# Input terms of four of sixteen scan states made on TensorE, and normalisations moved to ScalarE, in a bidirectional state-space and attention/expert kernel

**Trace summary.** The page is one execution under the profiler, slowest core; times in us unless marked ns, Lnnn a source line. Parts: engine busy times, 40 slices in busy tenths (PEclk is TensorE's granted clock), DMA queues, the critical chain, the costliest instruction groups (busy, mean ns, idle before and its releaser), DMA issues. The chain is left out here.

```text
span 1824.6 us, 27919 instructions
## 1 busy us (share of the span) xinstructions
PE 1290.3 (71%) x8048; PEld 890.5 (49%) x8048; DVE 1453.4 (80%) x2426; ACT 953.7 (52%) x1520; POOL 991.6 (54%) x908
## 2 busy tenths in 40 slices
PE   3666766586568667765776617789889898989743
PEld 1444545354446454454554403345666665666643
DVE  1999999999999999999999716477668686767422
ACT  4656655664665566556655122565555555546411
POOL 1777767776777677677777542024144243432443
PEclk9877877787788778777887557899999899989886
DMA  4122202220221122022202021125365454645762
GB/s 144 42 95 94 117 0 93 116 84 16 109 93 67 49 93 116 1 92 116 93 17 93 0 60 55 51 83 171 120 182 179 139 163 138 190 126 167 213 213 59
DMA packets 114406, 184.87 MB, mean 101 GB/s; under 512 B 10384, under 2 KB 87184, under 8 KB 109968
## 3 DMA queue, kind: packets, MB, share of 16 engines
q1 hardware_dynamic: 110192, 175.15, 27.9%
q0 software_dynamic: 4096, 8.40, 1.6%
HBM read 153.03 MB, written 25.89 MB: 98 GB/s over the span
## 5 line engine op out<-in xcount | busy, mean ns | idle before, releaser
L731 POOL TENSOR_TENSOR hc<-hb,cb 128x512 f32<-128x512 f32 x512 | 653.8, 1295 | 248.2 <-DVE hb L610 213.1
L610 DVE TENSOR_TENSOR_SCAN hb<-da,dbu 128x512 f32<-128x512 f32 x512 | 599.7, 1202 | 5.6 <-DVE stats L635 4.0
L499 ACT ACTIVATE da<-dt,a_neg 128x512 f32<-128x512 f32 x512 | 351.9, 717 | 353.7 <-DVE hb L610 304.1
L331 PE MATMUL yp<-ident,hc 128*128 128x128 f32 x2048 | 357.2, 316 | 66.4 <-POOL hc L731 65.8
L331 PEld LDWEIGHTS yp<-ident,hc 128*128 128x128 f32 x2048 | 296.1, 165 | 175.9 <-POOL hc L731 96.0
L603 DVE TENSOR_TENSOR dbu<-dtu,bp 128x512 f32<-128x512 f32 x512 | 323.9, 677 | 2.7 <-PE bp L319 2.1
L1750 DVE TENSOR_REDUCE mx<-ms 128x1 f32<-128x384 f32 (+3 forms) x352 | 219.4, 638 | 129.8 <-PE ms L1333 127.9
L1623 ACT ACTIVATE pt<-scores,lift 128x512 f32<-128x512 f32 x320 | 216.7, 685 | 183.6 <-PE scores L1374 182.8
L319 PE MATMUL bp<-st,sel 96*128 96x512 bf16 x256 | 116.1, 454 | 151.3 <-DVE dbu L603 148.7
L2084 POOL DMA_INDIRECT xs_scratch<-h2n,posi x64 | 63.5, 992 | 164.8 <-issue 117.5
L285 PE MATMUL wp<-xpad,wu 128*128 128x512 f32 x256 | 135.9, 623 | 23.1 <-ACT xpad L429 15.6
(11 more groups left out here) (215 smaller groups left out, 2077.0 us busy)
## 6 DMA issues: line engine op xcount, KB each, us to landing
cb<-c_scratch SPq DMA_DIRECT2D x16, 3072.0 KB, 11.9
wt<-ffn_w_e SPq DMA_DIRECT2D x120, 384.0 KB, 4.2
cb<-c_scratch SPq DMA_DIRECT2D x16, 1024.0 KB, 4.5
q<-q_scratch SPq DMA_DIRECT2D x96, 96.0 KB
xg<-xs_scratch SPq DMA_DIRECT2D x24, 256.0 KB, 3.9
ys_scratch<-ysb SPq DMA_DIRECT2D x24, 256.0 KB, 2.3
q_scratch<-qp SPq DMA_DIRECT2D x24, 128.0 KB
k<-k_scratch SPq DMA_DIRECT2D x32, 72.0 KB
```

The lines of the kernel that those rows point to most:

```text
L331: last = nc.tensor.matmul(yp[:, c, h * P:(h + 1) * P], src[:, c * P:(c + 1) * P], ident[:, :], is_transpose=True, start=(s < 0 and h == 0 ...
L499: nc.scalar.activation(da[:, s % NDA, :], dt[:, d, h, :], ACT.Exp, scale=a_neg[:, d, h, n:n + 1]).then_inc(da_done, 1)
L610: nc.vector.tensor_tensor_scan(hb[:, s % NHB, :], da[:, s % NDA, :], dbu[:, s % 2, :], 0.0, ALU.mult, ALU.add).then_inc(scan_done, 1)
L731: nc.gpsimd.tensor_tensor(hc[:, s % NHC, :], hb[:, s % NHB, :], cb[:, d, s // 2, :], ALU.mult).then_inc(hc_done, 1)
```

**Timings so far.**

| | before |
|---|---|
| time, median of 3 | 1828.65 us (1823.2 to 1834.53) |
| profiled execution | 1826.37 us, span 1824.6 us |
| busy over the span: TensorE, VectorE, ScalarE, GpSimd | 71%, 80%, 52%, 54% |
| stretch 400 to 900 us of the span: VectorE busy | 495.25 us of 500 |
| the same stretch: TensorE, ScalarE, GpSimd busy | 344.83, 294.54, 364.02 us |
| the same stretch: granted TensorE clock | 0.79 of full speed |
| one scan on VectorE (L610), mean | 1202 ns, 258 of them in that stretch |
| one product by C on GpSimd (L731), mean | 1297 ns in that stretch |
| one 128x128 transpose of such a product (L331), mean | 312 ns in that stretch |

**Computes.**

```python
def _mamba(x, Win, convw, convb, Wx, Wdt, bdt, Alog, Dp, Wout):
    u, z = split(x @ Win.T)
    u = silu(causal_conv4(u, convw) + convb)
    dtr, Bm, Cm = split(u @ Wx.T, [8, 24])
    dt = softplus(dtr @ Wdt.T + bdt)
    A = -exp(Alog)
    def step(h, ins):
        dt_t, u_t, B_t, C_t = ins
        h = exp(dt_t[..., None] * A) * h + (dt_t * u_t)[..., None] * B_t[:, None, :]
        return h, einsum('bdn,bn->bd', h, C_t)
    y = scan(step) + u * Dp
    return (y * silu(z)) @ Wout.T

a = layernorm(x)
xn = layernorm(a) * norm_g + norm_b
r = a + mamba_f(xn) + flip(mamba_b(flip(xn)))
x1 = x + layernorm(r)
out = x1 + layernorm(ffn(layernorm(x1)))
```

**Modification.** For states 2, 4, 6 and 14 VectorE no longer multiplies dt*u by B. TensorE transposes dt*u at the start of each unit (`pe_dtt`, 8 transposes, copied to SBUF by ScalarE), ScalarE builds diagonal matrices of B's values from the identity (`act_diag`, four for each state), and TensorE multiplies the two into PSUM (`pe_fill`, four float32 matmuls for each half), from which the scan reads. The fills stand at odd and even steps of TensorE's list (3 and 6, 7 and 10, 11 and 14, 27 and 30). Each of these states drops the matmul that spreads its row of B. The two normalisations of the input and that of the result, twelve 128x128 operations for each batch, go from VectorE to ScalarE as scale and bias, with the bias made on GpSimd; the store's addition on GpSimd (`pool_x1`) moves from step 18 to 21, and the normalisation that it waits for stands at step 28 of ScalarE's list. `dt` and `dtu` lose their second buffer.

```diff
+BY_PE = (2, 4, 6, 14)
+N_PE = len(BY_PE)
+DIAG_AT = (-1, 5, 11, 20)
+
+
+def made_by_pe(n):
+
+    return n in BY_PE
+
+
+def made_by_dve(s):
+
+    return sum(1 for i in range(s) if not made_by_pe(i // NH2))
+
+
+N_DBU = made_by_dve(STEPS)
+
+
+def dbu_banks():
+
+    banks = [0]
+    for n in range(1, NS):
+        banks.append(1 - banks[-1] if made_by_pe(n - 1) else banks[-1])
+    return banks
+
+
+DBU_BANK = dbu_banks()
+
+
+def dbu_bank(d, n):
+
+    return DBU_BANK[n] ^ (d * N_PE % 2)
...
+        def pe_bt(pe, b, d):
+
+            pe.wait_ge(soft_done, count(soft_done, b, 8 * d + 8))
+            pe.wait_ge(xd_done, count(xd_done, b, 4 * d + 2))
+            for c in range(TC):
+                last = nc.tensor.transpose(wp[:, 0, c * P:(c + 1) * P], xd[:, c * P:(c + 1) * P], ident[:, :])
+            last.then_inc(bt_ready, 1)
+
+        def pe_dtt(pe, b, d):
+
+            pe.wait_ge(dt_done, count(dt_done, b, 2 * d + 2))
+            pe.wait_ge(soft_done, count(soft_done, b, 8 * d + 8))
+            pe.wait_ge(bt_done, count(bt_done, b, d + 1))
+            for g in range(2):
+                for c in (2 * g, 2 * g + 1):
+                    for h in range(NH2):
+                        at = (c % 2) * DI + h * P
+                        last = nc.tensor.transpose(wp[:, g, at:at + P], dtu[:, h, c * P:(c + 1) * P], ident[:, :])
+                last.then_inc(dtt_ready, 1)
+
+        def pe_fill(pe, b, d, n, h):
+
+            e = BY_PE.index(n)
+            if h == 0:
+                pe.wait_ge(diag_done, count(diag_done, b, TC * (N_PE * d + e + 1)))
+                pe.wait_ge(dtt_done, count(dtt_done, b, 2 * d + 2))
+                pe_bank_free(pe, b, d, n)
+            else:
+                pe.wait_ge(scan_done, count(scan_done, b, STEPS * d + 2 * n - 1))
+            dst = dbu[:, dbu_bank(d, n), :] if h else bp[:, n % 2, :]
+            for c in range(TC):
+                last = nc.tensor.matmul(dst[:, c * P:(c + 1) * P], dtt[:, c, h * P:(h + 1) * P], diag[:, e % 2, c, :],
+                                        start=True, stop=True)
+            last.then_inc(fill_done if h else b_ready, 1)
+
+        def pe_bank_free(pe, b, d, n):
+
+            d_, m = (d, n - 2) if n >= 2 else (d - 1, NS + n - 2)
+            if made_by_pe(m):
+                pe.wait_ge(scan_done, count(scan_done, b, STEPS * d_ + 2 * m + 1))
+            else:
+                pe.wait_ge(dbu_done, count(dbu_done, b, N_DBU * d_ + made_by_dve(2 * m + 2)))
+
...
@@ -360,10 +451,17 @@
 
             for s in range(STEPS):
                 if s % 2 == 1 and s // 2 + 1 < NS:
-                    pe_b(pe, b, d, s // 2 + 1)
+                    if made_by_pe(s // 2 + 1):
+                        pe_fill(pe, b, d, s // 2 + 1, 0)
+                    else:
+                        pe_b(pe, b, d, s // 2 + 1)
+                if s % 2 == 0 and made_by_pe(s // 2 - 1):
+                    pe_fill(pe, b, d, s // 2 - 1, 1)
                 if s == STEPS - 1 and after:
                     pe_b(pe, *after, 0)
 
+                if s == 0:
+                    pe_dtt(pe, b, d)
                 if tail and s == 0:
                     pe_y(pe, *tail, STEPS - LAG_Y)
                 if tail and s < LAG_Y - 1:
...
                     if s == 21:
                         pe_xd(pe, *front)
...
+        def act_ln(act, b, k):
+
+            if k == 0:
+                act.wait_ge(rstd_done, count(rstd_done, b, 5))
+                act.wait_ge(x_kept, count(x_kept, b, 0))
+            else:
+                act.wait_ge(xt_ready, count(xt_ready, b, 0))
+            dst = (xln, xn)[k]
+            for c in range(TC):
+                nc.scalar.activation(dst[:, c, :], xin[:, c, :], ACT.Identity, bias=ln_b[:, k, c:c + 1],
+                                     scale=ln_r[:, k, c:c + 1]).then_inc(ln_norm, 1)
+
+        def act_x1t(act, b):
+
+            act.wait_ge(end_rstd, count(end_rstd, b, 4))
+            act.wait_ge(x1_stored, count(x1_stored, b, 0))
+            for c in range(TC):
+                nc.scalar.activation(x1t[:, c, :], res[:, c, :], ACT.Identity, bias=ln_b[:, 2, c:c + 1],
+                                     scale=rstd[:, 1, c:c + 1]).then_inc(x1t_done, 1)
 
...
+        def act_bt(act, b, d):
+
+            act.wait_ge(bt_ready, count(bt_ready, b, d + 1))
+            act.wait_ge(diag_done, count(diag_done, b, TC * N_PE * (d - 1)))
+            nc.scalar.activation(bt[:, d, :, :], wp[:, 0, :].rearrange("p (c n) -> p c n", c=TC)[:, :, 0:NS],
+                                 ACT.Copy).then_inc(bt_done, 1)
+
+        def act_dtt(act, b, d, g):
+
+            act.wait_ge(dtt_ready, count(dtt_ready, b, 2 * d + g + 1))
+            act.wait_ge(fill_done, count(fill_done, b, N_PE * d))
+            nc.scalar.activation(dtt[:, 2 * g:2 * g + 2, :], wp[:, g, :].rearrange("p (c n) -> p c n", c=2),
+                                 ACT.Copy).then_inc(dtt_done, 1)
+
+        def act_diag(act, b, d, e):
+
+            act.wait_ge(bt_done, count(bt_done, b, d + 1))
+            act.wait_ge(fill_done, count(fill_done, b, N_PE * d + e - 1))
+            for c in range(TC):
+                nc.scalar.activation(diag[:, e % 2, c, :], ident[:, :], ACT.Copy,
+                                     scale=bt[:, d, c, BY_PE[e]:BY_PE[e] + 1]).then_inc(diag_done, 1)
 
...
         def act_front(act, b, d, at, first=False):
+            if at in (12, 14) and d == 0:
+                act_ln(act, b, (at - 12) // 2)
...
                     act_ud(act, b, d, h)
+                act_bt(act, b, d)
+                if DIAG_AT[0] < 0:
+                    act_diag(act, b, d, 0)
 
...
         def act_unit(act, b, d, front=None, tail=None):
             for s in range(STEPS):
                 act_da(act, b, d, s)
+                if s in (3, 4):
+                    act_dtt(act, b, d, s - 3)
+                for e in range(N_PE):
+                    if s == DIAG_AT[e]:
+                        act_diag(act, b, d, e)
                 if tail and s in (14, 15):
                     act_ygt(act, *tail, s - 14)
+                if tail and tail[1] == 1 and s == 28:
+                    act_x1t(act, tail[0])
                 if front:
...
         def dve_dt(dve, b, d, k):
             if k == 0:
                 dve.wait_ge(soft_done, count(soft_done, b, 8 * d + 8))
-                dve.wait_ge(da_done, count(da_done, b, STEPS * (d - 1)))
-                nc.vector.tensor_tensor(dt[:, d], t_ln[:, :, :], t_relu[:, :, :], ALU.add).then_inc(dt_done, 1)
+                dve.wait_ge(da_done, count(da_done, b, STEPS * d))
+                nc.vector.tensor_tensor(dt[:, :, :], t_ln[:, :, :], t_relu[:, :, :], ALU.add).then_inc(dt_done, 1)
             else:
                 dve.wait_ge(dt_done, count(dt_done, b, 2 * d + 1))
-                dve.wait_ge(dbu_done, count(dbu_done, b, STEPS * (d - 1)))
-                nc.vector.tensor_tensor(dtu[:, d], dt[:, d], u[:, :, :], ALU.mult).then_inc(dt_done, 1)
+                dve.wait_ge(dbu_done, count(dbu_done, b, N_DBU * d))
+                dve.wait_ge(dtt_ready, count(dtt_ready, b, 2 * d))
+                nc.vector.tensor_tensor(dtu[:, :, :], dt[:, :, :], u[:, :, :], ALU.mult).then_inc(dt_done, 1)
 
...
+            nc.vector.tensor_tensor(dbu[:, dbu_bank(d, n) ^ h, :], dtu[:, h, :], bp[:, n % 2, :],
                                     ALU.mult).then_inc(dbu_done, 1)
 
         def dve_scan(dve, b, d, s):
-            dve.wait_ge(dbu_done, count(dbu_done, b, STEPS * d + s + 1))
+            n, h = s // 2, s % 2
+            src = dbu[:, dbu_bank(d, n) ^ h, :]
+            if not made_by_pe(n):
+                dve.wait_ge(dbu_done, count(dbu_done, b, N_DBU * d + made_by_dve(s + 1)))
+            elif h == 0:
+                src = bp[:, n % 2, :]
+                dve.wait_ge(b_ready, count(b_ready, b, NS * d + n + 1))
+            else:
+                src = dbu[:, dbu_bank(d, n), :]
+                dve.wait_ge(fill_done, count(fill_done, b, N_PE * d + BY_PE.index(n) + 1))
             dve.wait_ge(da_done, count(da_done, b, STEPS * d + s + 1))
             dve.wait_ge(hc_done, count(hc_done, b, STEPS * d + s + 1 - NHB))
-            nc.vector.tensor_tensor_scan(hb[:, s % NHB, :], da[:, s % NDA, :], dbu[:, s % 2, :], 0.0,
+            nc.vector.tensor_tensor_scan(hb[:, s % NHB, :], da[:, s % NDA, :], src, 0.0,
                                          ALU.mult, ALU.add).then_inc(scan_done, 1)
 
...
                     dve_ln_stats_wait(dve, front[0])
                 if tail and tail[1] == 1 and s == 16:
-                    dve.wait_ge(end_step, count(end_step, tail[0], 4))
+                    dve_end_stats_wait(dve, tail[0])
                 dve_scan(dve, b, d, s)
-                if s % 2 == 1 and s + 1 < STEPS:
-                    dve_dbu(dve, b, d, s + 1)
-                    dve_dbu(dve, b, d, s + 2)
+                n, h = s // 2 + 1, s % 2
+                if n < NS and not made_by_pe(n):
```

(93 more changed lines are left out.)

13 lines of the change are left out of this document (removed).

**Forecast.** The prediction took VectorE to bound the first layer: 1829 us, less 113 for products and normalisations removed, plus 75 for waits on fills and GpSimd, about 1790. It forecast 1788 us, range 1735 to 1835.

**After the run.** New time over old: 1.0054, so slower.

The changed kernel takes 1838.05 us (median of 36 runs, 1827.25 to 1847.31) against 1828.54 us before (36 runs, 1822.86 to 1841.67): a ratio of 1.0054, interval 1.0042 to 1.0066, so it is slower by half a per cent. The span of the profiled execution is 1837.8 us against 1824.6. TensorE's mean granted clock over the span is 0.867 of full speed against 0.82.

What follows compares the result with a forecast made beforehand.

Steps and rivals of the forecast that it cites:

- VectorE is the bound before, at 495 of 500 us: First layer: VectorE busy 495.25 of 500 us, about 62 us for a unit of 32 scans; other engines 59 to 73%.
- Eight products less in a unit are 5.4 us, 87 us in all: VectorE loses 8 of 32 products per unit, 8 x 0.677 = 5.4 us, 87 us over 16 units.
- Normalisations off VectorE, 27 us: Normalisations taken off VectorE: 15.5 us in eight units, some 27 us in all without the first and last batch's.
- Waits for fills, 3 to 4 us a unit, 55 us: Scans wait for second fills of states 4 and 6, behind other TensorE work: 3 to 4 us a unit, 55 together.
- GpSimd frees the scan's buffer 3 us late in every second unit, 20 us: GpSimd at step 21 waits for ScalarE's step 28, freeing the buffer about 3 us late: 20 us over seven units.
- ScalarE's added 6 us a unit fits in its idle time: ScalarE's extra work, 6 us a unit, was to fit in its idle time.
- The other side: TensorE at the lower clock in the crowded steps, 1880 us: Two fills cost 9 us a unit against 7 saved; with GpSimd's wait, near 1880 us; slower given 0.15.

**Why the prediction was wrong.**

The forecast was 1788 us (1735 to 1835), faster by over 1%; measured were 1838 us, slower by half a per cent.

**The main cause of the measured outcome is the move of the result's normalisation to step 28 of ScalarE's list.** It takes 1.28 us from VectorE in seven units, 9 us. With this part put back alone the kernel took 1813.75 us, a ratio to the kernel before of 0.9902 (0.9864 to 0.9939) in place of 1.0054 (1.0042 to 1.0066), so it cost some 28 us (21 to 35); done alone on the kernel before it cost 32 us (1861.44 against 1829.48). GpSimd stood 41.8 us in all before the addition that follows it, against 7.7 before; the scan waited 17.4 us for GpSimd's product; and the addition that makes dt took 3.3 to 3.95 us in these units in place of 1.53. The rest of the change, four states on TensorE and the input's normalisations on ScalarE, made the kernel 1% faster, about 18 us. That is far less than the time it takes from VectorE, since most of that came back as waits for the fills and as wider spacing of VectorE's operations. By the starts of the rows before, the input's normalisations alone are worth 16 us, an estimate; how much the four states gained beyond that no run shows, and it may be next to nothing.

Two steps of the prediction failed: the size of what the removed products free (87 us, where the rows give 54), and the hold-up by GpSimd, whose count ended at the scan (20 us, where the runs give about 37). The first made the gain small, the second turned it into a loss. Step by step, as the prediction put it:

- *VectorE is the bound before, at 495 of 500 us.* Right: in the kernel before it hardly waits in the steady part.
- *Eight products less in a unit are 5.4 us, 87 us in all.* Mis-sized. The mean of an operation, 0.677 us, is not what its removal frees: two neighbouring products occupy 1.18 us from the first's start to the next scan's, 0.59 each, so 128 of them are 75 us. Where a state made on TensorE is followed by a product, the new order also spreads scan and product apart: two states went from 6.84 to 5.99 us, 0.85 for each of 64 states, 54 us. That is 33 us less than the sum had. Going back to the order of before (both scans, then both products) gave only 3 us, since the scan then waited 23 us more for fills (and products 8.5 less for rows of B), so this spacing and the waits for fills are largely one loss seen twice and not two that can both be won.
- *Normalisations off VectorE, 27 us.* The size was about right: by the starts in the timeline four operations occupied 1.28, 1.11 and 1.24 us, in seven units 25 us. For the result's, taking it off was a loss.
- *Waits for fills, 3 to 4 us a unit, 55 us.* The mechanism was right: the scan waited 33.4 us for second fills, and products 11.1 us for rows of B (2.1 before), 42 us more in all. With the order of before on VectorE the two were 59.4 us, 57 more, about the size forecast. Putting the second fill one step earlier in TensorE's list cut the 33.4 to 6.3 us and the time by 19 us. The place was half wrong: state 4, which was to wait 3 us, waited 0.2 to 0.8 us in six units and not at all in the others. TensorE ran the 12 transposes ahead of its fill in 1.47 us in place of 2.11, at a mean granted clock of 1.00 over that row in place of 0.69. State 6, behind the output projection or the next unit's projection, waited 1.2 to 2.5 us in 14 units, 27 of the 33 us.
- *GpSimd frees the scan's buffer 3 us late in every second unit, 20 us.* The wait was right (17.4 us, up to 3.0 each). The step that failed is that the count ended there. GpSimd's backlog then held up dt, by about 2 us in each of seven units. The remainder of the projection (`rem`), late on GpSimd, also made ScalarE's softplus late, and VectorE stood 0.4 us for it in four of them. The price was 28 us net by the run with this part put back, which with the 9 saved is 37 gross, where the sum had 20.
- *ScalarE's added 6 us a unit fits in its idle time.* Right as a sum: ScalarE was busy 57 us more in the stretch of eight units, and scans waited 1.9 us in all for da; VectorE's waits show nothing beyond that for the lost second buffers of dt and dtu either. What counted was the place of one part in its list.
- *The other side: TensorE at the lower clock in the crowded steps, 1880 us.* Not what happened: the mean granted clock rose from 0.79 to 0.89 in the stretch 400 to 900 us.

In the sum, which is put together from single rows and is an estimate, 33 us of the miss of 50 are the size of the products' saving, 2 that of the normalisations and 17 GpSimd's hold-up, against 13 us that the fills cost less than feared. Some 3 us come from the start of the layer (the first `dtu` at 47.40 against 44.62 us), and 5 from dt, which stayed at 1.87 us in place of 1.53 even with the normalisation put back. That leaves 3 us, but GpSimd's hold-up is known only to some 7 us, and the sum closes no better than that.

What bears on dt is a rule of the Trainium skill, page "SBUF — State Buffer", section "Who interferes with whom": a VectorE instruction with two inputs in SBUF contends with a GpSimd instruction that reads SBUF, and the later one blocks. The trace agrees in kind: dt has two SBUF inputs and took 1.22 us with GpSimd idle at the start, 1.53 when it began late in a GpSimd product, and 3.95 when it began in the second of four products running without a gap, while the scan, with one input in PSUM, took 1.20 us on average in both kernels. It differs in length: by its end dt did not get its turn when the product then running had ended, but only after the two behind it as well.

**What to carry to other kernels.**

Work that is moved off the bounding engine takes a place in another engine's list, and what hangs on it takes on all that stands ahead of that place; follow it to the engine that waits there and to what that engine owes the bound, and count the backlog too. Take the worth of a removed operation from the starts of its neighbours, not from its mean duration. Putting one part back alone showed what the whole hid: it cost some 28 us and covered a gain of 1%.

**What the runs showed of the hardware.**

A VectorE addition of two SBUF operands (128 x 1024) took 1.22 us beside an idle GpSimd, and 3.95 us when it began in the second of four GpSimd multiplications that ran back to back (4.95 us): it ended 1.09 us after the last of them. In all 15 later units of the kernel before and of the changed one it ended 1.07 to 1.09 us after the last of such a run, whatever its own length (1.45 to 3.95 us), so it seems to have got no turn between two of GpSimd's instructions. In the other direction, GpSimd's product took 2.08 us in place of 1.30 where it began some 0.24 us behind the start of a VectorE multiplication of two SBUF operands (`dtu`, in both kernels). And with TensorE busier, 380 in place of 345 us of 500, its mean granted clock in that stretch was 0.89 in place of 0.79: the trace has 33% more matmul records there for 10% more busy time, and the mean transpose of a scan's product fell from 312 to 294 ns.
